# The end of an attention and expert block: three output pieces, two banks for the last context, scores in pairs

## The edit

The last two groups get a loop of their own: scores are issued two blocks at a time, group 14's turn of the last maxima comes ahead of its third block, and the products of the last group are made in halves of 256 queries, one in bank 6, the other in bank 7. The pair ahead's first half is no longer projected in the last group and copied and added by VectorE and GpSimd; both its halves are projected into banks 2 to 5, and the last projection adds onto them there. The last context is handled in three pieces, of two, one and one tile, each with its own turn, division, projection, addition and store. The ten dummy products before the last projection are gone.

```diff
-        LAST_PROJECTED = (2, 4)
+        LAST_PIECES = ((0, 2), (2, 3), (3, 4))
+        LAST_BANKS = (2, 3, 4, 5)
...
-            for half in range(2):
-                t = slice(2 * half, 2 * half + 2)
-                sp.wait_ge(s_last_acc, 1 + half)
-                sp.dma_start(out_tiles[B - 1][:, t, :], acc[:, (B - 1) * TB:, :][:, t, :]).then_inc(d_out, 16)
+            for n, (first, end) in enumerate(LAST_PIECES):
+                sp.wait_ge(s_last_acc, n + 1)
+                sp.dma_start(out_tiles[B - 1][:, first:end, :], acc[:, (B - 1) * TB + first:(B - 1) * TB + end, :]).then_inc(d_out, 16)
...
-                if u == 1 and p >= 1:
+                if u == 1 and 1 <= p < PAIRS - 1:
                     accumulate(p - 1, 0)
...
-            take_projected(PAIRS - 2, 0)
-            halves = [(slice(0, S // 2), slice(0, S // 64)), (slice(S // 2, S), slice(S // 64, S // 32))]
-            dve.wait_ge(s_pv, TB * GROUPS)
...
-            for half, (col, blocks) in enumerate(halves):
-                dve.transpose(turned[:, blocks].rearrange("p b c -> p (b c)"), ps[:, 6, col]).then_inc(s_last_pt, 1)
...
+            for n, (first, end) in enumerate(LAST_PIECES):
+                col = slice(first * P, end * P)
+                blocks = slice(first * P // 32, end * P // 32)
+                dve.wait_ge(s_pv, TB * GROUPS + min(n, 1))
+                dve.transpose(turned[:, blocks].rearrange("p b c -> p (b c)"), ps[:, 7 if n else 6, col]).then_inc(s_last_pt, 1)
...
-            for half in range(2):
-                dve.wait_ge(s_last_op, half + 1)
-                dve.wait_ge(s_acc, 2 * PAIRS - 3)
-                tiles = acc[:, (B - 1) * TB + 2 * half:(B - 1) * TB + 2 * half + 2, :]
-                bank = LAST_PROJECTED[half]
-                dve.tensor_tensor(tiles, ps[:, bank:bank + 2, 0:D], tiles, ALU.add).then_inc(s_last_acc, 1)
+            for n, (first, end) in enumerate(LAST_PIECES):
+                dve.wait_ge(s_last_op, n + 1)
+                dve.wait_ge(s_acc, 2 * PAIRS - 4)
+                tiles = acc[:, (B - 1) * TB + first:(B - 1) * TB + end, :]
+                dve.tensor_tensor(tiles, ps[:, LAST_BANKS[first]:LAST_BANKS[end - 1] + 1, 0:D], tiles, ALU.add).then_inc(s_last_acc, 1)
...
+            def weigh_last(st, half):
+
+                u = (GROUPS - 1) % 2
+                pe.wait_ge(s_exp, 8 * (GROUPS - 1) + HP * st + HP)
+                if st == 0:
+                    pe.wait_ge(s_vslot, GROUPS)
+                    pe.wait_ge(s_pt, GROUPS - 1)
+                    pe.wait_ge(s_prj, 2 * PAIRS - 4)
+                col = slice(half * S // 2, (half + 1) * S // 2)
+                for pr in range(HP):
+                    for side in range(2):
+                        j = pr + 2 * side
+                        last = pe.matmul(ps[32 * j:32 * j + 32, 6 + half, col], vslot[:, u, st, j, :],
+                                         probs[:, st, HP * pr + side, col], start=st == 0, stop=st == TB - 1)
+                if half or st == TB - 1:
                     last.then_inc(s_pv, 1)
...
-            for g in range(GROUPS):
+            for g in range(MAXED):
...
-                    if g + 1 < GROUPS:
-                        pe.wait_ge(s_mev, g + 2)
-                    else:
-                        pe.wait_ge(s_prj, 2 * p - 2)
+                    pe.wait_ge(s_mev, g + 2)
                     project(p - 1, 0)
...
+            for g in (MAXED, GROUPS - 1):
+                pe.wait_ge(d_mrow[g % 2], 64 * (g // 2) + 64)
+                scores(g, 0)
+                scores(g, 1)
+                weigh(g - 1, TB - 1)
+                if g == MAXED:
+                    pe.wait_ge(s_prj, 2 * PAIRS - 5)
+                    pe.wait_ge(s_mev, g + 1)
+                    turn_max(g + 1)
+                for st in range(TB - 1):
+                    scores(g, 2 * st + 2)
+                    scores(g, 2 * st + 3)
+                    if g == MAXED and st == TB - 2:
+                        pe.wait_ge(s_mev, g + 2)
+                        project(PAIRS - 3, 1)
+                    if g == MAXED:
+                        weigh(g, st)
+                    else:
+                        for half in range(2):
+                            weigh_last(st, half)
             for half in range(2):
-                weigh(GROUPS - 1, TB - 1, half)
+                weigh_last(TB - 1, half)
 
             def project_under_last():
-                for i in range(2):
-                    col = slice((2 + i) * P, (3 + i) * P)
-                    product(ps[:, LAST_PROJECTED[1] + i, 0:D], (ctxT_h[:, col], ctxT_l[:, col]),
+                pe.wait_ge(s_cTl, PAIRS - 1)
+                for t in range(TB):
+                    col = slice(t * P, (t + 1) * P)
+                    product(ps[:, LAST_BANKS[t], 0:D], (ctxT_h[:, col], ctxT_l[:, col]),
                             (woT_h[:, PAIRS % 2, :], woT_l[:, PAIRS % 2, :]), True, False)
 
-            def project_last(half):
-                pe.wait_ge(s_last_cT, half + 1)
-                for i in range(2):
-                    col = slice((2 * half + i) * P, (2 * half + i + 1) * P)
-                    last = pe.matmul(ps[:, LAST_PROJECTED[half] + i, 0:D], ctxT[:, col], woT[:, (PAIRS - 1) % 2, :],
-                                     start=half == 0, stop=True)
+            def project_last(n):
+                pe.wait_ge(s_last_cT, n + 1)
+                for t in range(*LAST_PIECES[n]):
+                    last = pe.matmul(ps[:, LAST_BANKS[t], 0:D], ctxT[:, t * P:(t + 1) * P], woT[:, (PAIRS - 1) % 2, :],
+                                     start=False, stop=True)
                 last.then_inc(s_last_op, 1)
 
             pe.wait_ge(s_exp, 8 * GROUPS)
             project_under_last()
-            keep_warm(10, 0)
-            for half in range(2):
-                project_last(half)
+            for n in range(len(LAST_PIECES)):
+                project_last(n)
```

More of the change, by code:

```diff
@@ L426, in _ @@
                     sp.dma_start(out_tiles[b], acc[:, b * TB:(b + 1) * TB, :]).then_inc(d_out, 16)
-            for half in range(2):
-                t = slice(2 * half, 2 * half + 2)
-                sp.wait_ge(s_last_acc, 1 + half)
-                sp.dma_start(out_tiles[B - 1][:, t, :], acc[:, (B - 1) * TB:, :][:, t, :]).then_inc(d_out, 16)
-            sp.wait_ge(d_out, 16 * (B + 1))
+            for n, (first, end) in enumerate(LAST_PIECES):
+                sp.wait_ge(s_last_acc, n + 1)
+                sp.dma_start(out_tiles[B - 1][:, first:end, :], acc[:, (B - 1) * TB + first:(B - 1) * TB + end, :]).then_inc(d_out, 16)
+            sp.wait_ge(d_out, 16 * (B - 1 + len(LAST_PIECES)))
         @block.gpsimd
@@ L1080, in _ @@
             dve.wait_ge(s_cTl, PAIRS - 1)
-            for half, (col, blocks) in enumerate(halves):
-                dve.transpose(turned[:, blocks].rearrange("p b c -> p (b c)"), ps[:, 6, col]).then_inc(s_last_pt, 1)
-                dve.wait_ge(s_last_pt, half + 1)
+            for n, (first, end) in enumerate(LAST_PIECES):
[3 more added lines that the diff above has]
+                dve.transpose(turned[:, blocks].rearrange("p b c -> p (b c)"), ps[:, 7 if n else 6, col]).then_inc(s_last_pt, 1)
+                dve.wait_ge(s_last_pt, n + 1)
                 dve.reciprocal(rsum[:, 1, blocks], turned[:, blocks, 0]).then_inc(s_last_rs, 1)
-                dve.wait_ge(s_last_rs, half + 1)
+                dve.wait_ge(s_last_rs, n + 1)
                 dve.tensor_tensor(ctx_sb[:, blocks, HD:], turned[:, blocks, HD:],
-                                  rsum[:, 1, blocks].unsqueeze(2).to_broadcast([P, S // 64, HD]), ALU.mult).then_inc(s_last_ctx, 1)
-                dve.wait_ge(s_last_ctx, half + 1)
+                                  rsum[:, 1, blocks].unsqueeze(2).to_broadcast([P, (end - first) * TB, HD]), ALU.mult
+                                  ).then_inc(s_last_ctx, 1)
+                dve.wait_ge(s_last_ctx, n + 1)
                 dve.transpose(ctxT[:, col], ctx_sb[:, blocks].rearrange("p b c -> p (b c)")).then_inc(s_last_cT, 1)
-            for half in range(2):
-                dve.wait_ge(s_last_op, half + 1)
-                dve.wait_ge(s_acc, 2 * PAIRS - 3)
-                tiles = acc[:, (B - 1) * TB + 2 * half:(B - 1) * TB + 2 * half + 2, :]
-                bank = LAST_PROJECTED[half]
-                dve.tensor_tensor(tiles, ps[:, bank:bank + 2, 0:D], tiles, ALU.add).then_inc(s_last_acc, 1)
+            for n, (first, end) in enumerate(LAST_PIECES):
[3 more added lines that the diff above has]
+                dve.tensor_tensor(tiles, ps[:, LAST_BANKS[first]:LAST_BANKS[end - 1] + 1, 0:D], tiles, ALU.add).then_inc(s_last_acc, 1)
         @block.tensor
@@ L1401, in weigh @@
                         last = pe.matmul(ps[32 * j:32 * j + 32, 6, col], vslot[:, u, st, j, :], probs[:, st, HP * pr + side, col],
-                                         start=(st == 0), stop=(st == TB - 1 and half == 1))
```

(4 more changed lines are left out.)

## The program it belongs to

```python
xn = _layernorm(x)                                  # x: (4, 512, 256)
qkv = (xn @ Wqkv_w.T + Wqkv_b).reshape(b, s, 3, H, HD)
q, k, v = qkv[:, :, 0], qkv[:, :, 1], qkv[:, :, 2]
scores = einsum('bthd,bshd->bhts', q, k) / sqrt(HD)
ctx = einsum('bhts,bshd->bthd', softmax(scores), v).reshape(b, s, d)
attention = ctx @ out_w.T + out_b
...
out = x + attention + experts_top1(xn)              # capacity, gelu, weighted
```

## The kernel as it stood

| | us |
|---|---|
| median of 3 runs | 372.9 (372.76 to 374.13) |
| profiled execution, own time | 372.09 |
| profiled execution, span | 370.3 |
| PE busy | 354.5 (96%) |
| PE weight loads | 239.8 (65%) |
| VectorE (DVE) busy | 274.3 (74%) |
| ScalarE (ACT) busy | 250.4 (68%) |
| GpSimd (POOL) busy | 202.7 (55%) |

### Its profile

The page is one execution under the profiler, slowest core; times in us unless marked ns, Lnnn a source line. Parts: engine busy times, 40 slices in busy tenths (PEclk is TensorE's granted clock), DMA queues, the critical chain, the costliest instruction groups (busy, mean ns, idle before and its releaser), DMA issues.

```text
span 370.3 us, 6693 instructions
## 1 busy us (share of the span) xinstructions
PE 354.5 (96%) x2533; PEld 239.8 (65%) x2533; DVE 274.3 (74%) x370; ACT 250.4 (68%) x328; POOL 202.7 (55%) x283
## 2 busy tenths in 40 slices
PE   7999997899999999999989999999999999999993
PEld 7889787899999999899953333334344343444332
DVE  3996673544638686866578999999999999999314
ACT  1656662755857465574846787887878888788880
POOL 3105746084473326352253467895988859968440
PEclk9999999999999999999999999999999999999999
DMA  7479979976976367652135134071623519020011
GB/s 241 154 267 336 336 243 300 390 257 230 264 218 198 135 216 202 225 159 77 36 81 136 58 89 86 19 159 58 154 78 89 116 39 217 4 60 4 2 59 57
DMA packets 35804, 56.03 MB, mean 151 GB/s; under 512 B 3966, under 2 KB 22732, under 8 KB 35772
## 3 DMA queue, kind: packets, MB, share of 16 engines
q1 hardware_dynamic: 27312, 34.54, 27.7%
q0 software_dynamic: 7232, 19.87, 20.6%
q10 hardware_dynamic: 1228, 1.19, 1.0%
HBM read 37.37 MB, written 17.83 MB: 149 GB/s over the span
## 4 chain that ended last, share of the span: by engine, by line
PE 84%; DVE 5%; DMA 3%; issue 2%; POOL 2%; ACT 2%; SPq 0%; POOLq 0%; ACTq 0%
PE ps L1401 15%; PE ps L1114 14%; PE ps L1116 13%; PE ps L1115 13%; PE ps L1383 11%; PE ps L1269 10%; PE ps L1109 5%; DVE negm L988 2%; PE ps L1104 2%; DMA parts_scratch<-parts 2%; DMA xd_even<-slots_scratch 1%; POOL acc L598 1%; ACT probs L805 1%; POOL xn L595 1%; DVE turned L1036 0%
## 5 line engine op out<-in xcount | busy, mean ns | idle before, releaser
L988 DVE TENSOR_REDUCE negm<-ps 128x2 f32<-128x1024 f32 x128 | 150.0, 1212 | 12.0 <-PE ps L1269 10.6
L805 ACT ACTIVATE probs<-ps 128x1024 f32<-128x1024 f32 x128 | 127.5, 1024 | 30.6 <-PE ps L1383 28.9
L463 POOL TENSOR_TENSOR wo_l<-raw_wo,wo_h 128x1024 fp32r<-128x1024 f32 x16 | 38.7, 2421 | 67.7 <-ACT wo_h L690 67.6
L1401 PE MATMUL ps<-probs,vslot 128*32 128x512 f32 (+1 forms) x640 | 71.4, 519 | 0.2
L1014 DVE TENSOR_TENSOR hidden<-g,hidden 128x640 fp32r<-128x640 f32 x32 | 31.9, 1000 | 47.3 <-ACT hidden L761 47.3
L1383 PE MATMUL ps<-stack 50*128 50x512 f32 x256 | 59.5, 466 | 0.4 <-ACT probs L805 0.2
L1269 PE MATMUL ps<-stack 48*128 48x512 f32 x256 | 56.9, 451 | 1.8 <-DVE negm L988 1.3
L1383 PEld LDWEIGHTS ps<-stack 50*128 50x128 f32 x256 | 23.7, 183 | 44.1 <-DVE negm L988 20.6
L502 POOL DMA_DIRECT2D stack<-parts_scratch x96 | 48.9, 525 | 0.4 <-PE ps L1116 0.4
L1114 PE MATMUL ps<-xdT_h,wi_h 128*128 128x320 f32 x128 | 40.4, 316 | 2.3 <-ACT hidden L761 1.8
L1269 PEld LDWEIGHTS ps<-stack 48*128 48x128 f32 x256 | 23.4, 184 | 27.7 <-ACT probs L805 17.0
(11 more groups left out here) (159 smaller groups left out, 605.1 us busy)
## 6 DMA issues: line engine op xcount, KB each, us to landing
stack<-parts_scratch POOLq DMA_DIRECT2D x96, 128.0 KB, 3.8
raw_wi<-in_L_ffn_wi SPq DMA_DIRECT2D x16, 512.0 KB, 5.2
raw_wo<-in_L_ffn_wo SPq DMA_DIRECT2D x16, 512.0 KB, 4.8
parts_scratch<-parts SPq DMA_DIRECT2D x16, 512.0 KB, 6.0
slots_scratch<-zeros POOLq DMA_DIRECT2D x1, 2560.0 KB, 10.1
acc<-in_L_attn_hidden_states SPq DMA_DIRECT2D x4, 512.0 KB, 5.3
expert_rows_scratch<-y_rows SPq DMA_DIRECT2D x8, 256.0 KB, 2.1
out<-acc SPq DMA_DIRECT2D x3, 512.0 KB, 4.1
```

The costliest lines, as they stand in the source:

```text
L463: pool.tensor_tensor(piece(k, wi_l, wo_l), piece(k, raw_wi, raw_wo), piece(k, wi_h, wo_h).bitcast(F32), ALU.subtract).then_inc(w_lo[k], 1)
L805: act.activation(probs[:, st, HP * pr:HP * pr + HP, :], ps[:, 2 * slot:2 * slot + 2, :], ACT.Exp, scale=SCALE).then_inc(s_exp, 1)
L988: dve.tensor_reduce(negm[:, g % 2, c:HG * TB:8], ps[:, slot:slot + 2, :], AX_X, ALU.max, negate=True).then_inc(s_red, 1)
L1401: last = pe.matmul(ps[32 * j:32 * j + 32, 6, col], vslot[:, u, st, j, :], probs[:, st, HP * pr + side, col], start=(st == 0), stop=(st == ...
```

## A guess before measuring

Taken as bound by the TensorE-ScalarE chain to about 359.8 us, then a serial VectorE-TensorE tail to 365.76. Last exponential +0.15, tail ending near 365.45 (0.3 earlier in all), store 0.1: -0.4, so 372.5 us, range 371.6 to 373.4.

## On the chip

The changed kernel takes 370.6 us (median of 9, 370.22 to 371.61) against 372.23 us for the kernel before in the same rounds (median of 9).

The account below looks back on a forecast made before the run.

Parts of the forecast that it names:

- the serial tail of VectorE and TensorE: Steps behind the last exponential, from about 359.8 to 365.76 us before; forecast to end near 365.45 us.
- the late turn: Group 14's turn of the last maxima, moved ahead of the third scores: 14 exponentials follow instead of 13, about +0.95 us.
- ScalarE's waits for scores: Waits of 1.5 us in all should mostly vanish; the one left in group 14 may cost some 0.3.
- +0.15 us together: Forecast shift of the last exponential, to about 359.95 us.
- the second bank saves 0.55 us: Tail: with two banks VectorE starts behind half of the 1.11 us of products, -0.55 us.
- a chain of VectorE on one tile: Tail: two chains on one tile each, estimated at 1.0 us, replace the second chain on half a bank.
- the three additions: End of the tail: VectorE's additions run back to back, 0.69 us and twice an estimated 0.38.
- the 364.0 forecast for the last turn: Tail: VectorE's last turn at about 364.0 us, with its additions behind it.
- the twelve matmuls of the pair ahead: Tail: the projection of the pair ahead on TensorE fits beneath VectorE's first chain.
- the smaller last store: End of the kernel: may be worth 0.1 us.
- the end comes over 2 us later: Slower case: late maxima rows start the last group over 2 us later, at about 375.0; slower had chance 0.06.
- the forecast of -0.4 us: Whole kernel: 0.3 us earlier with the terms up to the last addition, and 0.1 from the last store.

## Review

### Why the prediction was wrong

The main cause of the gain is the end of GpSimd, not the rewritten tail. Each engine closes with a DRAIN instruction, and the program ends when all are through. GpSimd's closing drain is over some 9.7 us behind its last operation. In the kernel before, that operation was the addition of the pair ahead's first half, done at 360.37 us, so the drain ended at 370.14 and the span at 370.3, though SyncE, which waits for the stores, was through at 368.1. The change projects that half on top of the last product and so takes the addition away; the last operation then ends at 355.70, the drain at 365.4, and the stores set the end. With that one addition given to VectorE and the old tail kept, the kernel took 370.5 us against 372.71, the same as the changed kernel's 370.59 beside it. With one idle copy put back on GpSimd behind the last exponential, the changed kernel took 372.73, and with one of 0.19 us as late as 364.98 us it took 376.87 (one execution).

**The step that failed** was the first one: that the serial tail of VectorE and TensorE, up to the last addition at 365.76 us, sets the end, so that a shorter tail is all that can be won. The end was set by GpSimd's drain at 370.14, and the removal of GpSimd's last addition, to which the prediction gives no term, was worth the whole gain. The sign was in the profile: the chain that ended last stopped at 365.76, the span at 370.3, and each of the last two stores took 2.1 us from its issue to its landing. The second store's issue started at about 365.8, right behind the last addition, so it had landed by about 367.9 (SyncE was through at 368.1), and some 2.4 us at the end had no owner. The issues in the timeline of before, and the stores in its view of transfers from 357 us on (KB each, median us to landing):

```profile
364.45 1.71 SPq L430 DMA_DIRECT2D out<-acc  x2
```

```profile
out<-acc SPq DMA_DIRECT2D x2, 256.0 KB, 2.1
```

**That the late turn costs one exponential (+0.95 us), that ScalarE's waits for scores of 1.5 us mostly vanish but for 0.3, and that this makes +0.15 us together.** The last exponential ended 0.05 us later, with the 0.52 us taken out by which the two traces differ upstream, so the forecast for it was right to 0.1 us. The parts were less so, and taken as written they come to -0.25 (0.95 less 1.5, plus 0.3) and not +0.15. Behind the turn, 14 exponentials in three runs took 13.20 us where 13 in five runs took 12.59: one more cost 0.6 us and not 0.95. The gaps between the runs fell from 1.27 us to 0.65; most of what is left is a wait of 0.59 at the start of the last group, where it had been 0.46. A wait of 1.25 us ahead of the third exponential is new, but no further cost: it is the place that the moved exponential left, and the first exponential behind the turn started only 0.06 us later, again with the 0.52 us taken out.

**That the second bank saves 0.55 us ahead of VectorE's chain.** It saved 0.33: the first half of the products took 0.68 us on the chain, and 0.13 more passed before the turn started, where the whole took 1.11 and 0.03.

**That a chain of VectorE on one tile takes 1.0 us.** It took 1.02, twice (the two turns start at 362.62 and 363.64 us in the timeline of after, the first addition at 364.66), and the three additions took 1.31 (estimated at 1.45). The last addition ended at 365.45 in the time of the trace before, as forecast, against 365.76. That it met the forecast so closely is luck in part: in that time the additions started 0.14 us later than the 364.0 forecast for the last turn, and they took 0.14 us less.

**That the twelve matmuls of the pair ahead fit beneath VectorE's first chain.** They ran from 361.40 to 363.10 us, the chain from 361.21 to 362.71, so the first of the last products started some 0.2 us behind its turned context. This cost nothing that the trace shows, since VectorE came to its additions only at 364.66.

**That the smaller last store is worth 0.1 us.** From the last addition's end to the stores' it took 2.3 us before (365.76 to 368.1) and 2.4 after (365.97 to 368.4). The smaller store landed 2.0 us behind its issue, where the larger had taken 2.1. But three issues stand back to back on SyncE's queue (1.39 us for the three, from 365.34), and the last one waits for the two ahead of it: it starts at about 366.3, some 0.3 us behind its addition. On the path to the stores the change thus gains 0.2 us by the traces, and by the medians nothing that can be told.

**That the end comes over 2 us later if the transfer of the last group's maxima is late.** It was late, by no more than the wait of 0.59 us at the start of the last group, where the kernel before had waited 0.46. The last group made it up, since in the kernel before its exponentials had waited for 0.74 us in all (0.46 and 0.28).

In sum, the forecast of -0.4 us was about right for the path it added up and blind to the one that ended the program.

### What to carry to other kernels

Before summing a tail, set the chain's last row beside the span, account for the store, and look at every engine's closing drain: time there that nothing accounts for may be the real end. An engine whose closing takes long must finish its last operation that much earlier. In the changed kernel the stores are over at 368.4 us, so by an estimate from the traces an operation of GpSimd that ends later than about 358.6 us (9.7 to 9.8 us sooner) moves the end, however small it is, and belongs on another engine. No run tries this border closely: last operations that ended 12.7 and 12.8 us ahead of the stores' end left the end alone, and those that ended 7.7, 7.4 and 3.4 us ahead of it moved it. Once that is done (here one addition moved), reshaping the remaining tail is worth only what the store's path shows.

### What the runs showed of the hardware that was not expected

GpSimd's closing drain lasted until 9.7 to 9.8 us behind the end of its last operation in the traces of all five kernels, for last operations of 0.19 to 1.27 us, while VectorE's and ScalarE's ended within 0.1 us of theirs in the kernel before and SyncE's took 7 to 13 ns. The Trainium skill ("VectorE: DVE Perf Modes", section "The DRAIN you can't avoid") speaks of drains of the runtime's preamble and postamble of about 12 ns, constant on all five engines. The closing drains here carry a line of the kernel itself, so it is not shown that they are the ones meant; SyncE's 7 to 13 ns are near that figure, GpSimd's 9.9 to 11.0 us are not. What GpSimd does in that time stays open. It is not waiting for its own transfers to land: in the kernel before, the last of them was issued at 329.7 us, and none of those issued from 280 us on took over 4.7 us to land, while the drain started at 359.1. Whether the drain would be shorter in a program that issues no transfers from GpSimd was not tried.
